# Edge loop of a graph layer: one-hots of four tiles in two broadcast instructions instead of one instruction per tile

**Profile.** One profiled execution on the slowest core, in us unless ns is written; L12 is line 12 of the kernel. 1 busy time (PEld: TensorE's weight loads), 2 busy tenths in 40 slices (PEclk: granted clock), 3 DMA queues, 4 the chain that ended last, 5 costly groups with the idle time before them and its releaser, 6 DMA issues.

```text
span 912.9 us, 15356 instructions
## 1 busy us (share of the span) xinstructions
PE 776.9 (85%) x3814; PEld 409.8 (45%) x3860; DVE 681.6 (75%) x2019; ACT 419.9 (46%) x1109; POOL 519.3 (57%) x525
## 2 busy tenths in 40 slices
PE   0686479999999999999999999998965599999992
PEld 0552134444444444444444444446643556555550
DVE  6999659999999999999999999996645222222220
ACT  0479645555555565555555655653352022221220
POOL 8100177777777777777777777720000357777762
PEclk9998979999999999999999999999977599999996
DMA  9339633333333333333333333440231258988876
GB/s 187 73 101 264 207 100 99 104 111 110 111 104 100 98 99 99 111 107 111 107 98 98 98 99 108 110 82 12 69 100 48 67 142 232 220 222 220 228 171 153
DMA packets 55892, 113.70 MB, mean 125 GB/s; under 512 B 11915, under 2 KB 24415, under 8 KB 55527
## 3 DMA queue, kind: packets, MB, share of 16 engines
q0 software_dynamic: 31472, 72.02, 30.8%
q1 hardware_dynamic: 23833, 41.09, 15.9%
q10 hardware_dynamic: 552, 0.17, 0.1%
HBM read 87.36 MB, written 23.82 MB: 122 GB/s over the span
## 4 chain that ended last, share of the span: by engine, by line
DVE 41%; issue 17%; PE 15%; DMA 11%; POOL 7%; DVEq 4%; ACT 3%; ACTq 0%; POOLq 0%; SPq 0%
DMA sum_tab<-shared,sidx 8%; DVE shared L1006 6%; DVE work L998 6%; POOL sum_tab L617 6%; DVE region L1031 5%; DVE work L1010 5%; DVE work L1004 5%; ACT shared L719 2%; DVE shared L1017 2%; PE ps L1300 2%; DVE shared L1001 2%; PE ps L1314 2%; DMA x<-in_x_dram 2%; DVE onehot L1040 1%; PE ps L1458 1%
## 5 line engine op out<-in xcount | busy, mean ns | idle before, releaser
L1314 PE MATMUL ps<-shared,onehot 128*64 128x256 f32 x1480 | 200.5, 391 | 18.4 <-ACT shared L753 8.8
L1300 PE MATMUL ps<-wf,work 128*128 128x512 f32 x370 | 205.2, 637 | 10.1 <-DVE work L984 7.4
L753 ACT ACTIVATE shared<-shared,work 128x128 f32<-128x128 f32 x555 | 176.8, 390 | 75.8 <-DVE shared L1001 75.8
L568 POOL DMA_INDIRECT shared<-node_tab,work x185 | 177.4, 959 | 57.2 <-issue 52.1
L558 POOL DMA_INDIRECT work<-edge_tab,idx x144 | 147.0, 1021 | 55.1 <-issue 30.8
L1314 PEld LDWEIGHTS ps<-shared,onehot 128*64 128x64 f32 x1480 | 93.8, 136 | 155.1 <-issue 131.1
L1031 DVE TENSOR_TENSOR region<-region,ps 128x512 f32 x185 | 124.4, 672 | 0.8 <-DVE region L1031 0.4
L604 POOL DMA_INDIRECT shared<-y_tab,eidx x48 | 48.0, 1001 | 131.0 <-DVE eidx L1170 113.2
L1006 DVE TENSOR_TENSOR shared<-ps,shared 128x384 f32<-128x384 f32 x185 | 100.7, 544 | 0.0
L617 POOL DMA_INDIRECT sum_tab<-shared,sidx x48 | 77.5, 1614 | 39.7 <-DMA sum_tab<-shared,sidx 20.8
L558 POOL DMA_INDIRECT work<-edge_tab,idx_all x41 | 41.9, 1021 | 93.3 <-DVE idx_all L973 81.1
(11 more groups left out here) (232 smaller groups left out, 1136.3 us busy)
## 6 DMA issues: line engine op xcount, KB each, us to landing
we<-in_L_ffn_w_dram SPq DMA_DIRECT2D x32, 512.0 KB, 5.6
region<-zero SPq DMA_DIRECT2D x1, 5120.0 KB, 32.0
shared<-node_tab,work POOLq DMA_INDIRECT x185
out_dram<-sum_tab SPq DMA_DIRECT2D x1, 2500.0 KB, 10.1
edge_tab<-shared SPq DMA_DIRECT2D x1, 2380.0 KB
work<-edge_tab,idx POOLq DMA_INDIRECT x144, 2.4
x<-in_x_dram SPq DMA_DIRECT2D x1, 2240.0 KB
node_tab<-tab_sb SPq DMA_DIRECT2D x10, 224.0 KB
```

The source lines that it names most:

```text
L568: nc.gpsimd.indirect_dma_start(xg[:, slot, :, :].rearrange("p a c -> p (a c)"), None, node_tab, bass.IndirectOffsetOnAxis(ap=rec_u[:, m4, ...
L753: ins = nc.scalar.activation(msg[:, t, 5 + i, :], msg[:, t, 8, :], ACT.Copy, scale=rec[:, m4, t, R_U + i:R_U + i + 1])
L1300: mm(ps[:, t % 2, :], h[:, b, 128 * t:128 * t + 128], wf2[:].rearrange("p g c -> p (g c)"), start=True, stop=False)
L1314: ins = mm(ps[COLS * half:COLS * half + COLS, 2 + t, 256 * part:256 * part + 256], lanes, msg[:, t, 4 * half + 2 * part:4 * half + 2 * par ...
```

**Old kernel.**

| what | value |
|---|---|
| time, median of 3 runs | 912.62 us |
| the profiled execution: its own time, its span | 914.64 us, 912.9 us |
| TensorE matmul busy | 776.9 us (85%) |
| VectorE busy | 681.6 us (75%) |
| GpSimd busy | 519.3 us (57%) |
| ScalarE busy | 419.9 us (46%) |
| chain that ended last, largest shares | VectorE 41%, issue 17%, TensorE 15%, DMA 11% |

**Reference program.**

```python
sj = xs[idx_j]; vj = xv[idx_j]                      # rows gathered by edge
Yv = Y1_SCALE * r_ij / norm(r_ij)
o0b = einsum('efi,ei->ef', vj, Yv) / sqrt(3.0)      # scalar product of three terms
h = shifted_softplus(f_ij @ Wf1 + bf1)
W = (h @ Wf2 + bf2) * rcut_ij[:, None]
m_s = s2 * W[:, :2 * F]                             # s2 holds sj * Y0 and o0b
m_v = v2 * W[:, 2 * F:4 * F]
agg = segment_sum(x_ij, idx_i, num_segments=n)      # x_ij: all messages of an edge
```

**Modification.** The four instructions per group that each made a weighted one-hot of one tile are replaced by two for the whole group: `lanes_of` compares the lane numbers with the targets of four tiles, and `weigh` multiplies the result with the edge weights. Both use broadcast operands of 4 x 64 elements per partition. They stand behind `make_h` in the third tile of the group before, and behind the messages of its fourth tile. The first step of the next tile's scalar product, `first_term`, moves into the place that the one-hot had. TensorE waits for the one-hots once per group number instead of once per tile number.

```diff
+            def first_term(q, m4, n2, t):
+
+                if t == 0:
+                    dve.wait_ge(s_xgin[m4 % 2], 64 * n2 + 16 * (REST if is_last(q) else HALF))
+                slot = HALF * (m4 % 2) + t
+                v.tensor_scalar(dot[:, 0, :], xg[:, slot, 1, :], rec[:, m4, t, R_U:R_U + 1], None, ALU.mult).then_inc(s_dot, 1)
+
             def messages(q, m4, n4, n2, t):
...
-                if t == 0:
-                    dve.wait_ge(s_xgin[m4 % 2], 64 * n2 + 16 * (REST if is_last(q) else HALF))
-
-                v.tensor_scalar(dot[:, 0, :], xs[:, 1, :], u[:, R_U:R_U + 1], None, ALU.mult).then_inc(s_dot, 1)
                 dve.wait_ge(s_w, T + 1)
...
-                if not is_last(q) and (t < REST or not is_last(q + 1)):
-                    one_hot(q + 1, (m4 + 1) % 4, n4 + (m4 + 1) // 4, t)
+                if not is_last(q):
+                    if t + 1 < HALF:
+                        first_term(q, m4, n2, t + 1)
+                    else:
+                        first_term(q + 1, (m4 + 1) % 4, n2 + (m4 + 1) // 2 - m4 // 2, 0)
                 dve.wait_ge(s_dot3, T + 1)
...
-            def one_hot(q, m4, n4, t):
...
-                v.tensor_scalar(onehot[:, slot, :], iota_f[:, 0:COLS], rec[:, m4, t, R_SRC:R_SRC + 1],
-                                rec[:, m4, t, R_W:R_W + 1], ALU.is_equal, ALU.mult).then_inc(s_onehot, 1)
...
+            def lanes_of(q, m4, n4):
+
+                dve.wait_ge(s_recin[m4], 64 * n4 + 16 * (REST if is_last(q) else HALF))
+
+                wait_if(dve, s_scat, HALF * (q - 1))
+                count = REST if is_last(q) else HALF
+                to = onehot[:, HALF * (m4 % 2):HALF * (m4 % 2) + count, :]
+                v.tensor_tensor(to, iota_f[:, 0:COLS].unsqueeze(1).broadcast_to([128, count, COLS]),
+                                rec[:, m4, 0:count, R_SRC:R_SRC + 1].broadcast_to([128, count, COLS]),
+                                ALU.is_equal).then_inc(s_lanes, 1)
+
+            def weigh(q, m4):
...
+                dve.wait_ge(s_lanes, q + 1)
+                v.tensor_tensor(to, to, rec[:, m4, 0:count, R_W:R_W + 1].broadcast_to([128, count, COLS]),
+                                ALU.mult).then_inc(s_onehot, 1)
...
                     if t == 2:
                         make_h(q + 1, (m4 + 1) % 2)
+                        lanes_of(q + 1, (m4 + 1) % 4, n4 + (m4 + 1) // 4)
+                    if t == 3:
+                        weigh(q + 1, (m4 + 1) % 4)
...
             def sum_edges(q, m4, t):
                 T = HALF * q + t
-                pe.wait_ge(s_onehot, T + 1)
+                pe.wait_ge(s_onehot, q + 1)
```

More of the change, by code:

```diff
@@ L299, in build @@
         s_onehot = sem("s_onehot")
+        s_lanes = sem("s_lanes")
         s_recT = sem("s_recT")
@@ L1009, in messages @@
                 dve.wait_ge(s_dot, 2 * T + 2)
-                link3 = v.scalar_tensor_tensor(dot[:, 2, :], xs[:, 3, :], u[:, R_U + 2:R_U + 3], dot[:, 1, :],
-                                               ALU.mult, ALU.add)
-                link3.then_inc(s_dot3, 1)
-                if not is_last(q) and (t < REST or not is_last(q + 1)):
-                    one_hot(q + 1, (m4 + 1) % 4, n4 + (m4 + 1) // 4, t)
+                v.scalar_tensor_tensor(dot[:, 2, :], xs[:, 3, :], u[:, R_U + 2:R_U + 3], dot[:, 1, :],
+                                       ALU.mult, ALU.add).then_inc(s_dot3, 1)
+                if not is_last(q):
[3 more added lines that the diff above has]
+                        first_term(q + 1, (m4 + 1) % 4, n2 + (m4 + 1) // 2 - m4 // 2, 0)
                 dve.wait_ge(s_dot3, T + 1)
@@ L1031, in accumulate @@
                 v.tensor_tensor(to, to, ps[:, 2 + t, :], ALU.add).then_inc(s_acc, 1)
-            def one_hot(q, m4, n4, t):
[L1035 to L1039, removed]
-                v.tensor_scalar(onehot[:, slot, :], iota_f[:, 0:COLS], rec[:, m4, t, R_SRC:R_SRC + 1],
-                                rec[:, m4, t, R_W:R_W + 1], ALU.is_equal, ALU.mult).then_inc(s_onehot, 1)
-            for t in range(HALF):
-                one_hot(0, 0, 0, t)
+            def lanes_of(q, m4, n4):
[7 more added lines that the diff above has]
+            def weigh(q, m4):
+                count = REST if is_last(q) else HALF
+                to = onehot[:, HALF * (m4 % 2):HALF * (m4 % 2) + count, :]
+                dve.wait_ge(s_lanes, q + 1)
+                v.tensor_tensor(to, to, rec[:, m4, 0:count, R_W:R_W + 1].broadcast_to([128, count, COLS]),
+                                ALU.mult).then_inc(s_onehot, 1)
+            lanes_of(0, 0, 0)
             make_h(0, 0)
+            weigh(0, 0)
+            first_term(0, 0, 0, 0)
             dve.wait_ge(s_agg0, 16)
```

**Estimate beforehand.** VectorE was taken to bound the edge loop; 0.80 to 0.88 us out and 0.66 us in per group gave 6 to 10 us over 46 groups, likeliest 7 us. Forecast 905.8 us, range 901 to 912.5 us.

**Outcome.** Change in run time: +1.5%.

The changed kernel takes 927.84 us (median of 4 runs, 924.32 to 928.2). The kernel before took 912.13 us beside it (median of 4). The ratio is 1.0149, with a 95% interval of 1.0104 to 1.0194 (the two medians alone would give 1.0172). So the change is slower, by 15.7 us between the medians and by 1.0% to 1.9% by the interval, where about 7 us less was forecast.

A forecast was written before the change was run, and what follows sets the result against it.

The forecast's parts named there:

- VectorE's sum: Edge loop, per group of four tiles: 0.80 to 0.88 us removed less 0.66 us added, a gain of 0.14 to 0.22 us.
- part of it may be kept by others: Edge loop: TensorE, 18 us idle in 350, and GpSimd, nearly without pause, may keep part of the 6 to 10 us gain.
- The early need for the rows: GpSimd's gathers in the edge loop: the moved first step needs the next group's rows about 1 us earlier; no separate price.
- The rival for slower: Broadcast instructions slowed beside GpSimd to 0.47 us or more each: 0.14 us more per group, near 919 us; slower had chance 0.09.

**Why the prediction was wrong.**

The main cause, shown: after the change GpSimd sets the pace of the edge loop, because the two new VectorE instructions have both operands in SBUF and hold back GpSimd's gathers and copies that start beside them. With one operand of each in PSUM, and everything else in the same order, the kernel took 913.9 us (913.97 us for the kernel before beside it); with both in SBUF 926.7 us (914.3 us beside it). The change itself took 927.84 us and the kernel before 912.13 us.

- **VectorE's sum was right.** The forecast was 0.14 to 0.22 us less per group of four tiles: 0.33 us for each broadcast instruction, against four one-hots taken out, so that an old place of 0.20 us closed four times. In the trace after, `lanes_of` takes 0.33 us from start to start (418.05 to 418.38). With one of the four gathers of neighbour rows per group left out, VectorE waited for nothing from 200 to 550 us and a group took 10.55 us against 10.75 before, 0.20 us less. That kernel took 901.7 us, a ratio of 0.9859 (0.9815 to 0.9903).
- **The step that failed** was "part of it may be kept by others", with GpSimd as a limit that stands still. The prediction had seen that GpSimd runs nearly without a pause, but put only part of the gain at risk and gave the new instructions no price on GpSimd. They had one: the time for which GpSimd is held rose from 0.34 to 0.74 us per group. A gather that meets `make_h`, an instruction with two SBUF operands just ahead of the new `lanes_of`, already took 1.45 us instead of 0.94 in the trace of before. That row carried the price of more such instructions, and the prediction did not use it; the mean of 1.021 us that it quoted for a gather of records has such cases in it. With `lanes_of` right behind `make_h`, the same meeting costs up to 1.77 us; the difference, 0.32 us, is `lanes_of`'s own step of 0.33 us. An index copy that meets both takes 0.87 us instead of 0.20.
- **GpSimd had nothing to spare.** Its eight gathers per group start 1.25 us apart where nothing holds them (419.60 to 420.85), 10.0 us. A copy of indices comes every second group: 0.20 us, and 0.93 us of idle time behind it (14.9 us in 16 times before) in place of the usual 0.30, so 0.83 us each. Together about 10.41 us per group, an estimate from those rows without any hold. The holds come on top. What the gathers took beyond 0.945 us and the copies beyond 0.20 us, added up over those that start from 200 to 550 us, is 11.1 us before the change, 23.3 us after it, 12.6 us with one operand in PSUM and 22.2 us in its control with both in SBUF: 0.34, 0.74, 0.39 and 0.70 us per group. With the 10.41 us that gives 10.75, 11.15, 10.80 and 11.11 us; the measured groups took 10.75, 11.11, 10.77 and 11.09 us. So by this estimate GpSimd, with the holds that it had, already filled a group before the change, and a VectorE that could go at 10.55 us gained nothing unless the holds shrank. They grew, and VectorE waited for rows for 16.2 us in 350 us, 0.51 us per group.
- **The early need for the rows was not the cause.** The prediction had named as a risk that the first step of the scalar product needs the next group's rows about 1 us earlier. With that step moved alone and the one-hots made as before, the kernel took 915.9 us, a ratio of 1.0015 (0.9992 to 1.0039). With the broadcast instructions kept and the rows asked for 1.1 us later, it took 926.8 us, 1.0126 (1.0084 to 1.0168). More time for a gather helps once; a gather pace that is too slow costs in every group.
- **The rival for slower had the right neighbour and the wrong victim.** It let GpSimd slow VectorE's broadcast instructions, to 0.47 us, a price for which the prediction showed no row. From 200 to 550 us they took 0.33 or 0.34 us from start to start in 57 of 62 cases and 0.39 us at most, and GpSimd waited instead. That the rival also ended in a slower kernel does not make its mechanism right.

Even with one operand in PSUM the kernel only returned to the time of before (ratio 0.9995, 0.9973 to 1.0018), at 10.77 us per group. VectorE's saving stayed hidden behind GpSimd, which `make_h` and, by less, the second and third steps of the scalar product (two SBUF operands as well) still hold. Whether freeing `make_h` as well would bring the loop to 10.55 us was not tried.

**What to carry to other kernels.**

When one engine's work is shortened, first add up the next engine's own time per round from start to start, and look in the trace for its longest instances: a gather of 1.45 us among others of 0.94 us tells what the neighbour can do to it. An instruction merged from several small ones is not only a price on its own engine. If it takes two whole operands from SBUF where the small ones took one (and two numbers per partition), it can cost GpSimd time, and a gather queue that already fills the round (10.75 us here) has no room for that. Putting one operand in PSUM kept VectorE's price and removed the hold of the new instructions.

**What the runs showed of the hardware.**

The hold is sharp. In three kernels a gather that started just behind `make_h` ended 0.82 to 0.84 us after the last of the adjoining VectorE instructions with two SBUF operands had ended: after `make_h` alone where `lanes_of` read PSUM (410.01 to 410.83) or did not exist (585.27 to 586.10), and after `lanes_of` where it read SBUF twice (418.46 to 419.30). An accumulate of 0.67 us with one operand in SBUF and one in PSUM, which followed directly in all three, added nothing.

`weigh` shows the same on a smaller scale. In the kernel after, the 14 gathers that began 0.06 to 0.17 us behind its start took 1.06 to 1.17 us and ended 0.81 to 0.83 us after it:

```profile
487.39 0.41 DVE L1055 TENSOR_TENSOR onehot<-onehot,work 128x256 f32<-128x256 f32 x1
487.45 1.17 POOL L559 DMA_INDIRECT work<-edge_tab,idx  x1 [0.31 <-issue]
```

With one operand in PSUM, eight gathers that began 0.16 or 0.17 us behind `weigh` took 0.96 or 0.97 us and ended 0.71 or 0.72 us after it: 0.1 us earlier than a hold by `weigh` would have let them, although it still writes into SBUF there.

The Trainium skill ("SBUF — State Buffer", section "Who interferes with whom") states that a VectorE instruction with two SBUF inputs contends with a GpSimd instruction that reads SBUF. By that rule the runs with SBUF and PSUM operands should differ as they did, and the trace agrees, with 0.87 us for a copy that usually takes 0.20 us and 1.77 against 1.43 us for a gather. That it is the read of the gather's offsets that is held fits both, but was not tested by itself.
